# Audio tower (tokenizer, gated attention, mixture of experts): the values' projection and the router's matmuls ahead of the scores in TensorE's unit

### Which function is being tuned?

```python
h = layernorm(gelu(windows(x) @ W + b))            # 32 x 92 tokens of 128
x = rms_norm(layernorm(h)); q, k, v = split(x @ w_qkv + b_qkv)      # 8 heads of 64
a_cum = cumprod(sigmoid(x @ w_a + b_a))            # along the 92 tokens
sim = einsum('bhid,bhjd->bhij', q * SCALE * a_cum, k / a_cum)
out = einsum('bhij,bhjd->bhid', where(causal, sim, 0), v)
h = h + out @ w_out + b_out
h = h + experts(layernorm(h))                      # 16 experts, the top 2 of each token
```

### What was edited?

In TensorE's `unit` three blocks move from behind the scores to in front of them: the transposes of `xm` (c == 0), the values' projection, and the rank matmuls (c == 3). Nothing else differs; no wait is added or removed.

```diff
                     project(bank[4], INNER + c * 128, g).then_inc(k_done, 1)
+                if c == 0 and has_set(g - 2):
+
+                    pe.wait_ge(xm_done, g - 1)
+                    pe.wait_ge(h2_done, g - 1)
+                    for k in range(len(tiles(g - 2))):
+                        mm = pe.transpose(bank[3][:, tile_cols(k)], xm[(g - 2) % XM][:, 0, k, 0:D], ident)
+                    mm.then_inc(xmT_ps, 1)
+                if n + 2 < BATCH:
+
+                    pe.wait_ge(vT_done, n + 2)
+                    project_v(n + 2)
+                if c == 3 and has_set(g - 2):
+                    pe.wait_ge(oT_done, min(n - 2, UNITS))
+                    rank(g - 2)
                 if has_unit(n - 1):
...
                     mm.then_inc(sim_done, 1)
-                if c == 0 and has_set(g - 2):
-
-                    pe.wait_ge(xm_done, g - 1)
-                    pe.wait_ge(h2_done, g - 1)
-                    for k in range(len(tiles(g - 2))):
-                        mm = pe.transpose(bank[3][:, tile_cols(k)], xm[(g - 2) % XM][:, 0, k, 0:D], ident)
-                    mm.then_inc(xmT_ps, 1)
-                if n + 2 < BATCH:
-
-                    pe.wait_ge(vT_done, n + 2)
-                    project_v(n + 2)
-                if c == 3 and has_set(g - 2):
-                    pe.wait_ge(oT_done, min(n - 2, UNITS))
-                    rank(g - 2)
                 if has_unit(n - 2):
```

More of the change, by code:

```diff
@@ L748, in unit @@
                     project(bank[4], INNER + c * 128, g).then_inc(k_done, 1)
[L749 to L760, removed]
                 if c == 0 and has_set(g - 2):
@@ L774, in unit @@
                     rank(g - 2)
+                if has_unit(n - 1):
+                    pe.wait_ge(qT_done, n)
+                    pe.wait_ge(kT_done, n)
+                    if n > 1:
+                        pe.wait_ge(attn_done, n - 1)
+                    for b in range(GB):
+                        t = slice(b * WIN, (b + 1) * WIN)
+                        for hd in range(2):
+                            f = slice(hd * DH, (hd + 1) * DH)
+                            mm = pe.matmul(sim[0:WIN, hd, t], kT[(n - 1) % 2][f, t], qT[(n - 1) % 2][f, t], start=True, stop=True)
+                    mm.then_inc(sim_done, 1)
                 if has_unit(n - 2):
```

### What does the profiler show before the change?

How to read it: one execution, slowest core, us unless ns; L and a number is a source line. 1 busy time by engine, 2 the same in 40 slices (tenths; PEclk the granted TensorE clock), 3 DMA queues, 4 the chain that set the end, 5 groups by cost and what they waited for, 6 DMA issues and landing times.

```text
span 460.5 us, 10462 instructions
## 1 busy us (share of the span) xinstructions
PE 385.6 (84%) x3191; PEld 342.4 (74%) x3192; DVE 284.7 (62%) x885; ACT 232.8 (51%) x597; POOL 158.8 (34%) x191
## 2 busy tenths in 40 slices
PE   3979999779999999999999794159999999999800
PEld 3979998647878787878787683059989998999700
DVE  4558886668677787878687633315555555555434
ACT  4366774577565656565747212114555555555400
POOL 0114344320010314342425356404444444454431
PEclk9999999999999999999999956559999999999965
DMA  8984420005950001010110011425211122221064
GB/s 289 304 325 168 149 120 0 25 2 194 437 204 2 30 13 31 25 36 19 37 36 25 29 36 46 129 51 186 83 55 51 50 53 57 57 69 46 4 229 164
DMA packets 24771, 44.49 MB, mean 97 GB/s; under 512 B 4231, under 2 KB 17450, under 8 KB 24092
## 3 DMA queue, kind: packets, MB, share of 16 engines
q1 hardware_dynamic: 18828, 35.01, 22.4%
q0 software_dynamic: 3456, 6.16, 4.2%
q10 hardware_dynamic: 2448, 2.83, 1.7%
HBM read 33.74 MB, written 11.22 MB: 98 GB/s over the span
## 4 chain that ended last, share of the span: by engine, by line
PE 50%; DVE 20%; issue 7%; DMA 7%; ACT 6%; POOL 3%; SPq 2%; DVEq 2%; ACTq 0%; POOLq 0%
PE bank L835 11%; PE sim L846 11%; PE bank L801 5%; PE sim L759 4%; DVE x_lo L1080 4%; DMA x_raw<-x_dram 4%; PE bank L787 4%; PE bank L604 3%; PE bank L606 2%; PE bank L605 2%; DVE log_sum L1212 2%; PE bank L712 2%; ACT xm L1021 2%; POOL rstd L1497 2%; PE bank L695 1%
## 5 line engine op out<-in xcount | busy, mean ns | idle before, releaser
L1040 ACT ACTIVATE hT<-bank,col 128x128 f32<-128x128 f32 x244 | 69.6, 368 | 75.9 <-PE bank L835 75.9
L1512 POOL DMA_INDIRECT results<-yg,xb x61 | 61.4, 1006 | 81.1 <-DVE yg L1405 81.1
L835 PE MATMUL bank<-xbT,w_blk 128*128 128x128 f32 x488 | 68.1, 284 | 1.5 <-DVE xbT L1388 0.7
L846 PE MATMUL sim<-w_all,hT 128*128 x488 | 68.0, 283 | 0.8 <-DVE yb L1403 0.8
L835 PEld LDWEIGHTS bank<-xbT,w_blk 128*128 128x128 f32 x488 | 61.1, 196 | 4.9 <-DVE xbT L1388 4.4
L846 PEld LDWEIGHTS sim<-w_all,hT 128*128 128x128 f32 x488 | 60.0, 194 | 2.2 <-issue 1.5
L1482 POOL DMA_INDIRECT sorted_rows<-xm,place_u x46 | 45.6, 990 | 36.4 <-DVE place_u L1304 24.3
L604 PE MATMUL bank<-x_hi,tw_hi 128*128 128x368 f32 x128 | 44.9, 351 | 10.3 <-DVE x_lo L1170 7.4
L1212 DVE TENSOR_TENSOR_SCAN log_sum<-log_growth,const 128x372 f32<-128x372 f32 x32 | 30.3, 948 | 26.2 <-ACT log_growth L949 26.2
L1403 DVE TENSOR_TENSOR yb<-sim,b_all 128x128 f32<-128x128 f32 x61 | 17.8, 291 | 46.3 <-PE sim L846 45.7
L605 PE MATMUL bank<-x_lo,tw_hi 128*128 128x368 f32 x128 | 43.1, 337 | 0.0
(11 more groups left out here) (165 smaller groups left out, 781.5 us busy)
## 6 DMA issues: line engine op xcount, KB each, us to landing
x_raw<-x_dram SPq DMA_DIRECT2D x14, 744.0 KB, 6.2
w_all<-w_dram SPq DMA_DIRECT2D x2, 4096.0 KB, 18.5
xb<-sorted_rows SPq DMA_DIRECT2D x61, 65.0 KB, 1.8
x_raw<-x_dram SPq DMA_DIRECT2D x4, 372.0 KB, 5.5
h_run<-h_rows SPq DMA_DIRECT2D x1, 1472.0 KB
h_rows<-h_all SPq DMA_DIRECT2D x7, 192.0 KB, 2.0
y<-results SPq DMA_DIRECT2D x5, 256.0 KB, 5.8
y<-results ACTq DMA_DIRECT2D x5, 256.0 KB, 6.2
```

Source lines behind the costliest of these rows:

```text
L835: mm = pe.matmul(bank[4 + slot % 2][:, f * BLOCK:(f + 1) * BLOCK], w1_blk[slot % 2][:, f * 128:(f + 1) * 128], xbT[slot % 2][:], start=Tru ...
L846: mm = pe.matmul(bank[6 + p][:, 0:D], hT[p][:, f, :], w2_all[:, bass.ds(e * FF + f * D, D)], start=f == 0, stop=f == FFC - 1)
L1040: ins = act.activation(hT[p][:, f, :], bank[4 + p][:, f * BLOCK:(f + 1) * BLOCK], ACT.Gelu, bias=b1_all[:, bass.ds(e * FFC + f, 1)])
L1512: pool.indirect_dma_start(results, bass.IndirectOffsetOnAxis(ap=xb[last][:, D:D + 1].bitcast(U32), axis=0), yg[last][:], None, bounds_chec ...
```

### How fast was the old version?

| | before |
|---|---|
| measured time | 461.78 us (461.37 to 461.84) |
| profiled execution: own time | 462.34 us |
| profiled execution: span of its instructions | 460.5 us |
| TensorE matmul busy | 385.6 us (84%) |
| VectorE busy | 284.7 us (62%) |
| ScalarE busy | 232.8 us (51%) |
| GpSimd busy | 158.8 us (34%) |
| mean granted TensorE clock | 0.926 |

### Faster or slower?

Slower: a run takes 3.5% more time than it did.

| | before | after |
|---|---|---|
| measured time, median of 6 runs each | 461.57 us (459.67 to 461.91) | 479.87 us (474.3 to 481.89) |
| ratio, 95% interval | | 1.0354 (1.0304 to 1.0405) |
| profiled execution: own time | 462.34 us | 477.89 us |
| profiled execution: span | 460.5 us | 476.0 us |
| TensorE matmul busy | 385.6 us (84%) | 390.4 us (82%) |

A forecast was written before the change was run, and what follows sets the result against it. TensorE was taken to bound the attention stage. Longer waits, 12.4 us net, against 1.5 us saved in tile changes left plus 11 us: 472.8 us predicted, range 467.5 to 477.5 us, chance of slower 0.91.

The forecast's parts named there:

- Bound: Attention stage, 120 to 260 us: TensorE bounds it; its waits for another engine recurring every group are all for xm.
- Two causes lengthen the wait: Wait for xm: late scores at c == 3 add 1.5 us, scores behind the wait in the next first unit 0.8 us.
- The wait for xmT: One unit after the wait for xm: this 0.53 us wait should vanish, since TensorE gets there later.
- Sum of the waits: Attention groups: 1.8 us in each of five (9 us), 1.1 us in the first, about 2.3 in the last; together 12.4 us.
- Scores beside attention-times-values: Attention units: both in 64-wide tiles now adjoin; if each of 32 pairs saved 0.05 us, 1.5 us less.
- Plus 11 us in all: Whole kernel: 12.4 us of longer waits against 1.5 us saved in tile changes leaves plus 11 us.

### Why the direction and the waits were right and the size was wrong

The main cause of the 3.5% is a wait in TensorE for the normalised rows xm, once per group of four units, which grew from 0.44 to 2.87 us, and the half clock that it set off. The change costs 12.7 us in waits, about 10 us in work at half clock, and gives back 4 to 5 us in tile changes. The two traces differ by 15.5 us, 2 to 3 us less than this sum; 1.6 us of that is time which the trace of before lost to half clock at another place.

- Bound: TensorE sets the pace of the attention units, and its waits for xm are where the change acts. Right. But these were called all of its recurring waits, 8.7 us in 8: of the 8.7 us two waits at the end are 6.2, the recurring ones are 0.2 to 0.5 us each, and a wait of 0.5 us for the transposed rows xmT recurred as well.
- Two causes lengthen the wait: the scores of a group's last unit come later, which delays xm by 1.5 us, and in the next unit the scores, 0.8 us of work, no longer fill the time before xm. Right: VectorE idled 1.47 us for the scores, and the wait became 2.87 us, which is 0.44 + 1.5 + 0.8 and a rest of 0.1. With the first unit of each group put back to the old order the wait was 2.04 us (only the delay); with the last unit put back instead it was 1.26 us (only the missing filling).
- The wait for xmT, 0.53 us per group, goes. Right: 3.9 us became 0.7.
- Sum of the waits 12.4 us. Right: 12.7 us by the traces.
- Scores beside attention-times-values save 0.05 us a pair, 1.5 us; the 0.05 was assumed, from no row. Too small: it is 0.17 us a unit (4.00 us instead of 4.18 in a unit without other work), 4.1 us over 24 units. With the values' projection moved in the middle units alone the kernel ran at 0.9919 of the time before (0.9889 to 0.9948). The trace of before held it: the last matmul of k and the scores start 0.26 us apart where the spacing of such matmuls is 0.17, and values to attention-times-values 0.33 us where it is 0.23, so each change to 64-wide tiles costs 0.1 us. Behind the change back, the first two matmuls of the values start 0.31 us apart instead of 0.23. In the new order scores to attention-times-values is 0.82 us, as scores to values was, so a unit saves one change to 64-wide tiles and one back, 0.1 + 0.08 us. The Trainium skill, TensorEngine Tiling (Array Packing), Key Properties, says that changing the tiling mode drains TensorE; the 0.1 us extra ahead of each 64-wide block agrees, but the change from the 64-row tiles of the scores to the 64-column tiles of attention times values shows no such extra here, and the measurement decides.
- Plus 11 us in all; measured were 16 us by the ratio and 18.3 by the medians. This is the step that failed: the sum has no term for the clock, it took all of TensorE's work at the duration it had before. The runs showed that behind the idle 2.87 us TensorE works at 1.2 GHz instead of 2.4, a granted clock of 0.50. From the transposes to the next unit's first matmul it takes 2.77 us at full clock (in a kernel with the wait filled by unused matmuls) and 4.29 or 5.01 us in the changed kernel. In two of the groups the clock was still low in the next unit, 0.5 us more. That makes 1.5 to 2.7 us per group, 9.7 us in all by the traces. With 14 unused matmuls in each of five waits, and xm as late as in the changed kernel, the clock stayed at 1.00 in these groups and the time fell from 1.0354 to 1.0148 of the time before, 9.5 us. Without this loss of clock the change thus costs 1.5%, 6.8 us, where 11 were forecast; about 2.6 us of that difference is the tile changes above, and the rest is open. So the forecast of 11 us was too high for what it counted and too low for what it left out.

The clock could have been read from the trace of before. Its wait for xm at the end of the attention units was 2.80 us, as long as the waits that the change was forecast to make (0.44 + 1.5 + 0.8 us), and behind it the three transposes took 0.90 us instead of 0.55 and the granted clock was 0.50 (the third number from the end of the second row, which is a stretch of time with the busy time of each engine in it):

```profile
264.57 0.90 PE L766 MATMUL bank<-const,xm 128*128 128x128 f32 x3 [2.80 <-ACT xm L1021]
```

```profile
264.50:275.00 10.50, 9.86 (x63) 9.00 (x64) 4.15 (x25) 2.57 (x8) 5.90 (x6) 0.50 0.12 40
```

A shorter one, 2.16 us for qT at 99 to 101.5 us, is followed by scores that take 1.54 us instead of 0.89, and the stretch 95 to 110 us has a granted clock of 0.89 where the full groups have 1.00:

```profile
101.52 0.45 PE L604 MATMUL bank<-xsT_hi,pw_hi 128*128 128x368 f32 x1 [2.16 <-DVE qT L1314]
...
103.15 1.54 PE L759 MATMUL sim<-qT,kT 64*92 64x92 f32 x16
```

In the trace of after, the same wait (2.17 us) left the clock as it was, 1.00 from 95 to 131 us: what a wait of this length does is not the same each time. The Trainium skill, TensorE: Matmul & The Clock Gate, HAM oscillation — how this bites in real kernels, describes a kernel in which the wait ahead of each tile brings back the half clock, so that every tile starts slow; the traces here agree, with 0.88 to 0.92 over each group behind a 2.87 us wait.

The spread of the changed kernel's runs fits the clock as well: 474.3 us went with a granted clock of 0.913, 477.9 and 478.6 us with 0.902, and 481.1 to 481.9 us with 0.896 to 0.898.

### What carries over to other kernels?

Before an order is changed on the bounding engine, find its recurring waits: what stood ahead of such a wait was free, and what feeds it is urgent. Here the scores were both, so they belonged first in the first and the last unit of a group and last in the two middle ones; that order measured 0.9919. When a forecast lengthens a wait that TensorE meets again and again, look in the trace for what a wait of such a length did to the granted clock, and price the work behind it at half clock too: here that added three quarters of the waits' own cost.

### What did the runs show of the hardware that was not expected?

- A wait of 2.04 us halved TensorE's clock for a part of one group (0.87 over the group, 25.8 us), and one of 2.03 us left it at 1.00 in the next (23.5 us); one of 2.87 us lowered it all five times, for 3.4 to 6 us.
- Matmuls whose results nothing uses made the changed kernel faster: 14 in each of five waits took 2% off it.
- A change from full-width to 64-wide matmuls cost 0.1 us and the change back 0.08 us, from 64-row to 64-column tiles nothing that can be seen.
